# A sixth gather unit in the ring in place of a third product buffer

### What is the reference?

```python
# n = 6250 nodes, 206250 edges sorted by dst, C = 256 = 8 heads x 32
h = (xn @ W).reshape(n, 8, 32)
a1 = sum(h * attn_l, -1); a2 = sum(h * attn_r, -1)
e = leaky_relu(a1[src] + a2[dst], 0.2)
ex = exp(e - segment_max(e, dst)[dst])
alpha = ex / segment_sum(ex, dst)[dst]
out = segment_sum(h[src] * alpha[:, :, None], dst) + bias
...
x = x + out + mix(xn)            # a linear attention over all nodes
x = x + ffn(layernorm(x))        # the two chosen experts of eight, then a layer norm
```

### Which lines change?

`RU`, the slots of the ring, goes from 5 to 6, and `MS`, the product buffers, from 3 to 2. Both are of the same size, so `work` stays as large. The three banks stay. The waits written with `RU` and `MS` follow: GpSimd waits for the scaling of unit u - 6 instead of u - 5, and ACT, before it writes weights of step n, for the sum of step n - 2 instead of n - 3.

```diff
-RU = 5
-MS = 3
+RU = 6
+MS = 2
...
-assert MS == len(MB) and KS == 512
+assert KS == 512
```

### Where does the old version spend its time?

The page is one execution under the profiler, slowest core; times in us unless marked ns, Lnnn a source line. Parts: engine busy times, 40 slices in busy tenths (PEclk is TensorE's granted clock), DMA queues, the critical chain, the costliest instruction groups (busy, mean ns, idle before and its releaser), DMA issues.

```text
span 2521.6 us, 32726 instructions
## 1 busy us (share of the span) xinstructions
PE 1966.0 (78%) x8717; PEld 1428.5 (57%) x8717; DVE 1665.6 (66%) x3557; ACT 956.7 (38%) x2085; POOL 1580.5 (63%) x1713
## 2 busy tenths in 40 slices
PE   8677677777777777777777668878886658899998
PEld 6455455555554555555555556666665444577776
DVE  7476767666766766666676667777777877433335
ACT  5433434333333333333333433323233546333332
POOL 4677777777777777777777777777777774000000
PEclk9888978887889888878888888888888789899999
DMA  7455555555555555555555556655555552100000
GB/s 237 137 146 150 146 146 150 145 145 151 146 143 151 146 146 147 146 145 149 146 146 149 144 150 174 166 167 166 167 167 146 137 137 73 40 19 12 19 19 27
DMA packets 164182, 330.66 MB, mean 131 GB/s; under 512 B 35700, under 2 KB 82394, under 8 KB 164014
## 3 DMA queue, kind: packets, MB, share of 16 engines
q0 software_dynamic: 78144, 220.11, 32.8%
q1 hardware_dynamic: 84418, 108.26, 14.4%
q10 hardware_dynamic: 1452, 0.38, 0.1%
HBM read 302.21 MB, written 26.39 MB: 130 GB/s over the span
## 4 chain that ended last, share of the span: by engine, by line
POOL 33%; PE 21%; issue 20%; DVE 10%; DMA 7%; POOLq 4%; ACT 2%; DVEq 2%; SPq 0%; ACTq 0%
POOL work L678 33%; PE bank L1203 7%; DMA work<-h_tab,cols 6%; PE bank L1193 5%; POOLq L671 4%; PE bank L1141 4%; DVE work L1606 3%; PE bank L954 2%; DVE acc L1614 1%; DVE zs L1547 1%; DVEq L1528 1%; DVE work L1440 1%; DVE a2c L1549 1%; DVEq L1541 1%; DVE a2c L1552 1%
## 5 line engine op out<-in xcount | busy, mean ns | idle before, releaser
L678 POOL DMA_INDIRECT work<-h_tab,cols x1612 | 1531.1, 950 | 503.0 <-issue 468.5
L1141 PE MATMUL bank<-work 128*128 128x264 f32 x3608 | 1080.4, 455 | 29.6 <-DVE work L1606 29.3
L1141 PEld LDWEIGHTS bank<-work 128*128 128x128 f32 x3608 | 788.4, 226 | 211.1 <-DVE work L1606 34.1
L1606 DVE TENSOR_TENSOR work<-work,bank 128x1024 f32<-128x1024 f32 x451 | 547.9, 1215 | 116.2 <-issue 108.2
L781 ACT ACTIVATE bank<-a2c 128x64 f32<-128x64 f32 x226 | 51.5, 228 | 1214.3 <-DVE a2c L1554 1214.3
L1017 PE MATMUL bank<-a2p,work 128*128 x1808 | 94.8, 194 | 413.1 <-ACT work L775 398.1
L1547 DVE TENSOR_REDUCE zs<-bank 128x128 f32<-128x384 f32 x226 | 125.0, 553 | 364.4 <-POOLq L667 362.4
L1017 PEld LDWEIGHTS bank<-a2p,work 128*128 128x128 bf16 x1808 | 76.1, 103 | 503.0 <-issue 496.6
L1440 DVE TENSOR_TENSOR work<-bank,cols 128x1024 f32<-128x1024 f32 x226 | 275.0, 1217 | 0.0
L775 ACT ACTIVATE work<-work,ones 128x1024 bf16<-128x1024 bf16 x226 | 259.5, 1148 | 7.4
L773 ACT ACTIVATE work<-work,pcol 128x1024 bf16<-128x1024 bf16 x226 | 256.0, 1133 | 11.6 <-DMA work<-dst_d 11.6
(11 more groups left out here) (295 smaller groups left out, 1947.5 us busy)
## 6 DMA issues: line engine op xcount, KB each, us to landing
work<-dst_d SPq DMA_DIRECT2D x226, 256.0 KB, 3.8
work<-h_tab,cols POOLq DMA_INDIRECT x1612
h_tab<-acc SPq DMA_DIRECT2D x49, 132.0 KB, 2.5
xnt_d<-qx_c SPq DMA_DIRECT2D x49, 128.0 KB, 2.5
q2t_d<-qx_c SPq DMA_DIRECT2D x49, 128.0 KB, 2.9
out<-wqkv SPq DMA_DIRECT2D x15, 384.0 KB, 2.5
X<-x SPq DMA_DIRECT2D x5, 1024.0 KB, 11.2
qx_c<-xnt_d SPq DMA_DIRECT2D x17, 128.0 KB
```

The source lines that it names most:

```text
L678: nc.gpsimd.indirect_dma_start(out=work[:, (r * G + g) * TW:(r * G + g + 1) * TW], out_offset=None, in_=h_tab, in_offset=bass.IndirectOffs ...
L1141: ins = mm(bank[MB[n % len(MB)]][:, 0:TW], hot[b % HQ][:, s * G + g, :], M[n % MS][:, g, :], start=(g == 0), stop=(g == G - 1))
L1606: v.tensor_tensor(m, a, ex, ALU.mult).then_inc(msg_ready, 1)
```

### How long did it take before?

| | before |
|---|---|
| time, median of 3 runs | 2521.18 us (2521.14 to 2521.82) |
| the profiled execution's own time | 2523.35 us |
| its span | 2521.6 us |
| mean granted TensorE clock | 0.874 |
| PE busy | 1966.0 us (78%) |
| DVE busy | 1665.6 us (66%) |
| GpSimd busy | 1580.5 us (63%) |
| ACT busy | 956.7 us (38%) |

### What was predicted before the run?

GpSimd's gathers, one per 1.26 us on average, were taken to set the pace. Sixth slot and later wait sum to about zero in the loop, with perhaps 0.5 us added at the end: 2521.7 us, range 2516 to 2530.

### Faster or slower?

About level: a run takes 0.14% less time than it did.

| | before | after |
|---|---|---|
| time, median of 31 runs each | 2519.64 us (2516.21 to 2524.16) | 2516.39 us (2513.06 to 2519.24) |
| ratio | | 0.9986 (0.9981 to 0.9992) |
| the profiled execution's own time, and its span | 2523.35, 2521.6 us | 2523.11, 2521.4 us |
| mean granted TensorE clock | 0.874 | 0.898 |

The changed kernel is faster by 3.25 us, 0.14% (0.08 to 0.19%). The two profiled executions differ by 0.2 us only, so these two traces don't hold the gain. They do show what the change does in the loop. First the gathers' line of the profile after (duration min/median/max, first and last start; then what ended idle time), which answers the earlier trace rows, followed by the semaphore with which GpSimd announces a unit.

A forecast was written before the change was run, and what follows sets the result against it.

The forecast's parts named there:

- A sixth slot in the ring removes nothing: GpSimd's gathers: idle gaps ending with the vector engine's product, 0.31 us each, are ordinary, so five slots are already enough.
- the sixth slot covers the consumers' lag: Gather loop: the later wait's delay fits in slack and the extra slot covers the lag, for a sum about zero.
- the time lost between gathers: GpSimd, 82.2 to 2112.6 us: all time lost between its 1612 gathers is about 14 us.
- The later wait delays ScalarE, and slack absorbs it: Catching-up batch: TensorE's next pick and first step begin some 2 us later; the loop stays within the gathers' supply.
- the loop that the prediction added up: Per batch: sum, 0.2, 2.3, pick 0.4, first to second step 4.7 to 5.9; 7.9 to 9.1 us against 8.93 supply.
- The end slips by perhaps 0.5 us: After the last gathers: weights wait 1.7 us for matmuls, of which perhaps 0.5 us reaches the last sum.
- Giving up the third product buffer costs a wait and brings nothing: ScalarE, writing weights, must wait for the sum two steps before; the vector engine gains no wait; no gain was named.
- the sum is about zero: Gather loop: the later wait's delay fits in slack and the sixth slot covers the lag, so the net effect is about zero.
- The strongest way to a slower end: TensorE steps at low clock, 3.9 us, stop the gathers; 0.1 us per batch gives 2544 us; slower given 0.17.

### Why was the prediction wrong?

The forecast was 2521.7 us, within 2516 to 2530 us. That is 0.5 us above the 2521.18 us of the kernel before: a sum of about zero and a slightly later end. Measured was 2516.39 us against 2519.64 us, 3.25 us (0.14%) faster. The time lies in the range, near its lower end, and the direction was missed.

**A sixth slot in the ring removes nothing: right as far as the runs can tell.** The prediction read from the gathers' row that GpSimd sets the pace and does not wait for a free slot. With six slots, but GpSimd held to the lead of five, the kernel took 2521.80 us against 2526.58 us (ratio 0.9987), and with five slots and two product buffers 2523.64 us (0.9984); the changed kernel took 2522.53 us in the same comparison. The gain doesn't need the slot. In the trace before, the tightest slot was free 0.79 us ahead of its gather, with a gap 0.07 us longer than usual; the next tightest was free 2.46 us ahead. The prediction also said that the sixth slot covers the consumers' lag. No cover was needed: in the trace of the kernel with five slots and two product buffers the smallest lead was 1.44 us. It put the time lost between gathers at 14 us, from a spacing of 1.2515 us; in that trace the usual spacing is 1.2535 us, which leaves 11 us. Nothing hangs on the difference.

**The later wait delays ScalarE, and slack absorbs it: right.** With two product buffers ScalarE writes the weights of a step only when the matmuls of the step two before it are done, where it used to ask for the step three before. Expected were, in the batch read near 1210 us, transposed one-hots ending near 1218.8 us instead of 1215.6, and TensorE's next pick and step some 2 us later; after the change the one-hots of that batch ended at 1218.71 us, and the pick began 1.72 us later than before, 0.44 of which the batch brought along. ScalarE's wait in the loop grew from 2.6 to 239.4 us, and the gathers took 2029.4 us instead of 2030.4. In the loop that the prediction added up to 7.9 to 9.1 us, the terms with a figure give 7.6 to 8.8 us; the first one has none. The kernel before with only this wait moved took 0.9996, 0.9998 and 1.0004 of its time in three comparisons.

**The end slips by perhaps 0.5 us: neither seen nor excluded.** The wait near the end, put at 1.7 us, was 3.06 us. The last sum began 18.29 us after the last gather's start, against 18.36 us before, but in single executions of one kernel this distance differs by more than 1 us (18.36 and 17.25 us before; 18.29, 17.79 and 20.26 us changed).

**Giving up the third product buffer costs a wait and brings nothing, so "the sum is about zero": this is the step that failed.** The prediction had no term for a gain from the missing buffer: it put it at nothing without a reason. With the third product buffer dropped and nothing put in its place the kernel took 2523.64 us against 2526.58 us, 2.9 us less (estimated ratio 0.9984, 0.9975 to 0.9993; the quotient of the two medians is 0.9988). The changed kernel's three ratios are 0.9986, 0.9980 and 0.9985; the unchanged kernel against itself gave 1.0003 (0.9992 to 1.0014). On one chip the changed kernel gave 0.9985 (0.9976 to 0.9994) and the later wait alone 1.0004 (0.9995 to 1.0013). So the main cause of the 3.25 us, as far as the runs show, is that the kernel has two product buffers instead of three: every kernel without the third buffer came out at 0.9980 to 0.9987, every kernel that kept it and had the later wait at 0.9996 to 1.0004. The sixth slot isn't needed for it. Against the later wait as the cause stand mainly two things: the comparison on one chip just told, and the three ratios of the later wait alone, which average 0.9999. The kernel with only the buffer dropped and the kernel with only the wait moved stood side by side once, at 2523.64 and 2524.46 us, and that pair alone doesn't separate them.

**What stays open** is how two buffers save 3 us. The kernel that kept all three in memory and used two in turn gave 0.9996 (0.9987 to 1.0005), which neither shows the gain nor excludes 0.9990, and it was not run beside the changed kernel. If it truly has no gain, turning two buffers is not the cause, and places in memory would be what is left. But then two different shifts must do the same: in the kernel with five slots the product buffers lie as before and the one-hots one buffer lower; in the changed kernel the one-hots and all behind them lie as before and the product buffers one buffer higher. If the turn of two is the cause, that run merely missed a gain of this size. No run decides between the two. Nor does a trace show where the time went: 31 executions of the changed kernel spread from 2513.06 to 2519.24 us, more than the gain. The comparison matters too (the kernel before took 2526.58 us in one, on one chip, and 2520.13 us in another, on a second). GpSimd's gathers also run at one of two paces, 4.7 us apart over the loop (told below), and whether the kernels fall into the faster one equally often was not counted. Any mechanism would be a guess.

**The strongest way to a slower end** was that TensorE starts many steps at its low clock, at 3.9 us instead of 2.0, so that the loop grows longer than the 8.93 us that the gathers take per batch and stops them. It did not come: in the trace after, no slot was freed less than 6.98 us before its gather. The clock even went the other way. TensorE's granted clock in the loop rose from 0.85 to 0.88 between 90 and 2100 us, as these windows show (us; busy time of each engine, clock, DMA share, GB/s), first before, then after:

```profile
90.00:2100.00 2010.00, 1497.79 (x6723) 1091.11 (x6724) 1425.74 (x2890) 747.26 (x1663) 1514.65 (x1595) 0.85 0.55 150
```

```profile
90.00:2100.00 2010.00, 1461.52 (x6723) 1061.82 (x6724) 1430.06 (x2892) 756.58 (x1661) 1515.22 (x1596) 0.88 0.55 150
```

For nearly the same number of matmuls TensorE was busy 36 us less. It is the later wait that goes with the higher clock: over the whole execution every run of a kernel with the later wait was granted 0.893 to 0.908, and every run without it whose clock is on record 0.867 to 0.884. Why is not shown. The time doesn't follow it: the kernel with the later wait alone has a clock of 0.88 in the loop too, without the gain. That fits with gathers that set the pace.

### What carries over to other kernels?

When one engine issues back to back and never waits for a slot, as here, expect nothing from more slots ahead of it: measure how long a slot has been free when it is taken before paying for another. A buffer that seems free of charge may not be: when a change trades one thing for another, time each half of the trade alone. For effects of 0.1% one trace says little; time many runs, on one chip, with the unchanged kernel as a rival and the single parts of the change beside it.

### What did the runs show of the hardware that was not expected?

The pace at which GpSimd issues gathers has two levels, and one kernel shows both. The gathers' rows of the changed kernel, in two of its executions, on two chips:

```profile
L678 POOL DMA_INDIRECT work<-h_tab,cols x1612: 943/949/1712, 84.0 to 2111.7; - x180
```

```profile
L678 POOL DMA_INDIRECT work<-h_tab,cols x1612: 940/946/1712, 84.3 to 2107.2; - x180
```

The median gather takes 949 or 946 ns. The mean distance of two starts (those under 1.3 us) is 1.2534 us in the first and 1.2505 us in the second, steady over the whole loop; over 1611 distances that is 4.7 us, more than the change is worth. The kernel before shows both as well (1.2535 and 1.2504 us), so the level doesn't belong to a kernel. What sets it is not known. The rest of the difference between executions is in two things. In each of the eleven traces 20 to 34 distances of two starts are 1.3 us or more; together they hold 8 to 14 us beyond the usual distance. Waiting for a slot doesn't explain them: in the tightest place of any trace, with the slot free 0.79 us ahead, the gap was only 0.08 us longer than usual. And the first gather starts anywhere from 82.0 to 84.9 us.

TensorE's granted clock was raised by a wait on another engine: with ScalarE's wait one step later and nothing else changed, it was 0.894 to 0.905 in all 34 executions, against 0.867 to 0.884 without it.
